# Four graph layers on one core: layer 0's running maxima moved ahead of the last item's products

## The chip, the cores and the metric

## The reference, cut to what matters

Four graph layers run one after the other over 6250 nodes of 128 values and 100000 edges, each followed by an addition of its input and a normalisation. Only the first one, layer 0, is touched. It is an attention over edges with 4 edge types and 4 heads. For each edge a score is computed from the rows of its two nodes, and the scores are turned into weights by a softmax over the edges of one type that end in the same node:

```python
seg = et * N + dst
m = jax.ops.segment_max(alpha, seg, num_segments=n_seg)
a = jnp.exp(alpha - m[seg])
denom = jax.ops.segment_sum(a, seg, num_segments=n_seg)
alpha_n = a / denom[seg]
msg = (xj * alpha_n[..., None]).reshape(-1, H * C)
msg = msg * edge_importance[et][:, None]
out = jax.ops.segment_sum(msg, dst, num_segments=N)
```

## The kernel before, in words

Layer 0 works through *items*. An item holds up to four edges (slots) for each of 128 destination nodes, one node to a partition. Four items, u = 0 to 3, make a *batch*, and two batches, b = 0 and 1 with buffers of their own, make a turn of the loop; k counts the batches, 56 of them here. The softmax is an online one: the sums carried so far are shrunk whenever the running maximum grows, so each batch depends on the one before it.

The engines run their own programs and meet at semaphores:

- GpSimd gathers source rows, 16 indirect DMAs for a batch (`gather`, L991). A buffer is refilled two batches later, item by item, once its products are made (semaphore `prods`).
- VectorE runs, for batch k, in the order that `turn` (L1216) writes out by hand: `weights`; `weigh` of item 0; `carry_on`; `weigh` of items 1 and 2; `scores` of the next batch; `weigh` of item 3; `maxima` of the next batch. It is one queue: whatever stands behind a waiting instruction waits too.
- `scores` (L1100) waits for the gathered rows at L1118 and ends at L1141. `maxima` (L1144) takes running maxima with two scans and writes the shrink arguments; its last instruction, L1157, signals `shr_arg`. `weights` (L1184) waits for ScalarE's answer, `shr_ok`, and multiplies the exponentials by the shrink factors.
- `weigh` (L1160) multiplies gathered rows by weights, two instructions of 128x1024 at L1167, and signals `prods`.
- TensorE adds up an item's products in PSUM with matmuls against the identity: four at L1083, and one at L1090 for the sum carried from the item before. A matmul in fp32 is two entries in the trace, so an item is eight at L1083 and two at L1090.
- `carry_on` (L1177) shrinks the last sum of the batch before for item 0. It waits until TensorE has finished that batch's item 3, `summed`. Between the items of a batch ScalarE does the same (`pass_on`, L1046).
- ScalarE also takes the exponentials of the scores (L1006) and of the shrink arguments (`shrinks`, L1012), and copies finished sums out of PSUM (`keep`).
- SyncE brings in index and item records and stores slot records; nothing of it is touched.

The tables of the next layers start only when layer 0 has ended on all engines, behind a barrier. The flag `ahead` is true for layer 0, which alone calls `attention`.

Of the kernel before, what the change touches and what calls it, by code (L numbers as in the profile page):

```python
# [65 lines left out]
def gnn(nc, xT, src, dst, windows, edges, W0, W0T, attI, attJ, probs, importance, bias0,  # L66
# [24 lines left out]
    with top:  # L91
# [22 lines left out]
        def bc(ap, axis, n):  # L114

            v = ap.unsqueeze(axis)
            shape = list(v.shape)
            shape[axis] = n
            return v.to_broadcast(shape)

        def flat(ap):
            return ap.rearrange("p a c -> p (a c)")
# [741 lines left out]
        def attention(tag, T, table, own, acc, g, prod, zt, last_max):  # L864
# [12 lines left out]
            with ExitStack() as ph:  # L877
# [221 lines left out]
                def _(dve):  # L1099
# [44 lines left out]
                    def maxima(k, b):  # L1144
                        V.tensor_tensor_scan(run_max[:, :, :].rearrange("p l u -> p (l u)"),
                                             lift[:, :, :].rearrange("p l u -> p (l u)"),
                                             item_max[:, :, :].rearrange("p l u -> p (l u)"), 0.0, ALU.add, ALU.max)
                        dve.drain()
                        V.tensor_tensor_scan(flat(last_max)[:, ::-1], lifts[:, 1:][:, ::-1],
                                             flat(run_max[:, :, :])[:, ::-1], 0.0, ALU.add, ALU.max)  # L1150
                        dve.wait_ge(shr_ok, k + 1)
                        V.tensor_tensor(shrink_arg[:, 0, :, 1], run_max[:, :, 0], lift[:, :, 1], ALU.add)
                        V.tensor_copy(shrink_arg[:, 0, :, 2:B + 1], lift[:, :, 2:B + 1])
                        dve.drain()
                        V.tensor_tensor(shrink_arg[:, 1, :, 1:B + 1], item_max[:, :, 1:B + 1], last_max[:, :, 1:B + 1],
                                        ALU.subtract)
                        V.tensor_tensor(shrink_arg[:, 0, :, 1], shrink_arg[:, 0, :, 1], last_max[:, :, 1],  # L1157
                                        ALU.subtract).then_inc(shr_arg, 1)

                    def weigh(k, b, u):  # L1160

                        dve.wait_ge(summed, k * B + u + 1 + (2 if u % 2 else 0))
                        w = wt[b][:, u, :, :]
                        if T > 1:
                            for s in range(0, S, 2):
                                two = slice(s, s + 2)
                                last = V.tensor_tensor(  # L1167
                                    prod[PROD[u]][:, two, :].rearrange("p s (t h c) -> p s t h c", t=T, h=H),
                                    bc(w[:, two, :].rearrange("p s (t h) -> p s t h", t=T), 4, C),
                                    bc(g[b][:, u, two, 0:D].rearrange("p s (h c) -> p s h c", h=H), 2, T), ALU.mult)  # L1170
                        else:
                            last = V.tensor_tensor(prod[PROD[u]][:, :, :].rearrange("p s (h c) -> p s h c", h=H),
                                                   bc(w, 3, C),
                                                   g[b][:, u, :, 0:D].rearrange("p s (h c) -> p s h c", h=H), ALU.mult)
                        last.then_inc(prods, 1)

                    def carry_on(k, b):  # L1177

                        dve.wait_ge(summed, k * B + 4)
                        V.tensor_tensor(carry[0][:, :].rearrange("p (l c) -> p l c", c=C),  # L1180
                                        sums[1 - b][B - 1][:, 0:T * D].rearrange("p (l c) -> p l c", c=C),
                                        bc(shrink[b][:, 0, :, 1], 2, C), ALU.mult).then_inc(carried, 1)

                    def weights(k, b):  # L1184

                        dve.wait_ge(weighed, k + 1)
                        dve.wait_ge(shr_ok, k + 2)
                        dve.wait_ge(kept, k * B + B)
                        V.tensor_tensor(wt[b], sc[b][:, :, :, :],
                                        bc(shrink[b][:, 1, :, 1:B + 1].rearrange("p l u -> p u l"), 2, S), ALU.mult)  # L1190
                        V.tensor_copy(item_z[:, :, 0:1], run_z[1 - b][:, :, B:B + 1])
                        dve.drain()
                        V.tensor_reduce(item_z[:, :, 1:B + 1].rearrange("p l u -> p u l"),
                                        wt[b].rearrange("p u s l -> p u l s"), AX.X, ALU.add)
                        dve.drain()
                        V.tensor_tensor_scan(run_z[b][:, :, :].rearrange("p l u -> p (l u)"),
                                             shrink[b][:, 0, :, :].rearrange("p l u -> p (l u)"),
                                             item_z[:, :, :].rearrange("p l u -> p (l u)"), 0.0, ALU.mult, ALU.add
                                             ).then_inc(z_ok, 1)
# [16 lines left out]
                    def turn(i):  # L1216
                        for b in range(2):
                            k = i * 2 + b
                            if not ahead:
                                scores(i, b)  # L1220
                                maxima(k, b)
                            weights(k, b)
                            weigh(k, b, 0)
                            carry_on(k, b)
                            weigh(k, b, 1)
                            weigh(k, b, 2)
                            if ahead:
                                scores(i + b, 1 - b)
                            weigh(k, b, 3)
                            if ahead:  # L1230
                                maxima(k + 1, 1 - b)

                    with dve.Fori(0, n) as i:
                        turn(i)
# [1489 lines left out]
```

## Time and profile before

| what | value |
|---|---|
| time, median of 3 runs | 8156.89 us (8156.69 to 8159.76) |
| the profiled execution's own time | 8158.53 us |
| its span in the trace | 8156.8 us |
| mean granted TensorE clock over the span | 0.714 |

The span is the time from the first to the last instruction in the trace. Layer 0's loop lies between about 400 and 1630 us of it. Names in rows are the program's tiles with the layer's tag, the engine is PE (TensorE), DVE (VectorE), ACT (ScalarE), POOL (GpSimd) or SP (SyncE), and L1083 is line 1083 of the kernel. In a timeline row the numbers are start and length in us, x2 means two such instructions in a row, and the bracket gives the idle time of the engine ahead of it and what ended it.

### The profile page before, as it was taken

Reading aid. Unit: us, or ns where it says so; the run is one execution under the profiler, and the core shown is the slowest. Engines: PE = TensorE matmul, PEld = TensorE weight load, DVE = VectorE, ACT = ScalarE, POOL = GpSimd, SP = SyncE. Lnnn points to the kernel's source line nnn. Section 1 sums busy time; section 2 is a strip of 40 time slices with the busy share of each in tenths; the row PEclk is TensorE's granted clock in tenths of the full one; section 3 lists DMA queues with packets and bytes.
Section 4 is the critical chain, followed back from the end, with each engine's and each line's share of the span. In section 5 each row is a group of like instructions: output and inputs, shape, how many; then the busy total and the mean of one; then the engine's idle time right before and its main releaser. Section 6 shows DMA issues by size and latency. Waiting matters only on the chain. (4 is left out here: it accounts for less than half of the span.)

```text
span 8156.8 us, 81423 instructions
## 1 busy us (share of the span) xinstructions
PE 4222.6 (52%) x14438; PEld 2666.4 (33%) x14438; DVE 4880.2 (60%) x10888; ACT 1809.6 (22%) x3758; POOL 5749.7 (70%) x5435
## 2 busy tenths in 40 slices
PE   6278888733333433333333334777777755544442
PEld 5233333323332322222222222333334333333331
DVE  7289898766666545555455555665656555544443
ACT  0423333222222312222222223121112111110002
POOL 1577777637777567777577774777777578888886
PEclk8699999956555655555655557999999877755555
DMA  1543434543333334343333333555555534344444
GB/s 49 170 74 74 73 74 73 61 127 108 102 108 108 87 99 110 109 112 108 98 110 110 109 110 101 168 169 167 169 168 167 127 34 36 36 36 36 36 36 96
DMA packets 673822, 804.66 MB, mean 99 GB/s; under 512 B 312241, under 2 KB 513273, under 8 KB 672600
## 3 DMA queue, kind: packets, MB, share of 16 engines
q0 software_dynamic: 317520, 531.92, 32.3%
q1 hardware_dynamic: 313896, 114.11, 5.5%
q10 hardware_dynamic: 42336, 157.90, 5.4%
q8 instruction: 20, 0.33, 0.0%
q14 instruction: 50, 0.41, 0.0%
HBM read 578.06 MB, written 225.40 MB: 99 GB/s over the span
## 5 line engine op out<-in xcount | busy, mean ns | idle before, releaser
L1726 POOL DMA_INDIRECT big<-table_layer,slot_rows_L x2400 | 2297.3, 957 | 907.7 <-issue 766.0
L2486 POOL DMA_INDIRECT sums_by_source<-big,to x800 | 1265.3, 1582 | 279.8 <-issue 208.3
L1745 PE MATMUL own_ps_L<-of_tile_L,big 50*128 50x16 f32 x1224 | 283.2, 369 | 2074.7 <-DVE fade_L L1881 2064.6
L991 POOL DMA_INDIRECT big<-table_layer,idx_L x912 | 896.8, 983 | 330.1 <-issue 295.1
L2054 POOL DMA_INDIRECT big<-table_layer,rec_m x904 | 869.3, 962 | 275.5 <-issue 269.7
L1745 PEld LDWEIGHTS own_ps_L<-of_tile_L,big 50*128 50x128 f32 x1224 | 271.2, 324 | 2148.2 <-issue 2139.6
L2085 PE MATMUL ps<-big,w 128*128 128x512 f32 x1792 | 864.2, 628 | 0.0
L1083 PE MATMUL sums_L<-h,ident 128*128 128x512 f32 x1344 | 641.1, 622 | 299.8 <-DVE h L1167 299.8
L1902 DVE TENSOR_TENSOR_SCAN big<-h,products_L 128x1122 f32<-128x1122 f32 x300 | 747.4, 2491 | 10.3
L1862 DVE TENSOR_TENSOR z_L<-own_ps_L,big 128x64 f32<-128x64 f32 x150 | 39.1, 261 | 1168.3 <-DMA big<-table_layer,slot_rows_L 1168.3
L2294 PE MATMUL psM<-h,big 128*128 x1600 | 378.6, 411 | 625.3 <-issue 625.3
L1737 PE MATMUL psH_L<-w,h 128*128 128x256 f32 x1584 | 667.8, 604 | 0.0
L2146 DVE SCALAR_TENSOR_TENSOR big<-ps,nbb,big 128x128 f32 x1792 | 544.3, 345 | 124.3 <-PE ps L2085 73.0
L1895 DVE TENSOR_TENSOR products_L<-products_L,big 128x512 f32<-128x512 f32 x600 | 613.3, 1066 | 0.0
L2124 DVE TENSOR_TENSOR big<-big 128x256 f32<-128x256 f32 x904 | 325.2, 421 | 480.7 <-DMA big<-table_layer,rec_m 476.4
L2294 PEld LDWEIGHTS psM<-h,big 128*128 128x128 f32 x1600 | 325.6, 301 | 690.5 <-issue 690.5
L2106 ACT ACTIVATE big<-psX,ba 128x512 f32<-128x512 f32 x450 | 284.4, 683 | 1165.3 <-PE psX L2075 1156.8
L1737 PEld LDWEIGHTS psH_L<-w,h 128*128 128x128 f32 x1584 | 487.5, 319 | 111.6
L1083 PEld LDWEIGHTS sums_L<-h,ident 128*128 128x128 f32 x1344 | 257.0, 197 | 671.9 <-issue 503.8
L2085 PEld LDWEIGHTS ps<-big,w 128*128 128x128 f32 x1792 | 348.2, 205 | 357.9 <-issue 357.9
L2075 PE MATMUL psX<-ident,big 128*128 128x128 f32 x1800 | 268.4, 297 | 365.6 <-DVE big L2124 364.7
L2356 ACT ACTIVATE big<-psM 128x512 f32<-128x512 f32 x200 | 119.4, 597 | 1272.7 <-PE psM L2294 841.1
(445 smaller groups left out, 7266.0 us busy)
## 6 DMA issues: line engine op xcount, KB each, us to landing
hidden_edge_parts<-big ACTq DMA_DIRECT2D x72, 768.0 KB
hidden_edge_parts<-big ACTq DMA_DIRECT2D x72, 640.0 KB
big<-table_layer,slot_rows_L POOLq DMA_INDIRECT x2400
h<-in_edges ACTq DMA_DIRECT2D x75, 384.0 KB
h<-in_edges ACTq DMA_DIRECT2D x75, 320.0 KB
table_layer<-xr SPq DMA_DIRECT2D x49, 298.0 KB
big<-table_layer,idx_L POOLq DMA_INDIRECT x912
big<-table_layer,rec_m POOLq DMA_INDIRECT x904
```

Source lines behind the costliest of these rows:

```text
L991: G.indirect_dma_start(out=g[b][:, u, s, :], out_offset=None, in_=table, in_offset=bass.IndirectOffsetOnAxis(ap=at, axis=0)).then_inc(gath ...
L1083: PE.matmul(sums[b][u][:, 0:T * D], ident[:, :], prod[PROD[u]][:, s, :], start=(s == 0), stop=False, skip_group_check=True)
L1726: G.indirect_dma_start(out=ring[b][:, s, :], out_offset=None, in_=tab1_d[l], in_offset=bass.IndirectOffsetOnAxis(ap=at_rows[b][:, s, R_POS ...
L1737: last = PE.matmul(psH[:, c * HID:(c + 1) * HID], eT[b % 2][:, c * P:(c + 1) * P], w1[:, 1, :], start=True, stop=True)
L1745: last = PE.matmul(own_ps[:, c * SLOTS:(c + 1) * SLOTS], own1T[:, c * P:(c + 1) * P], of_tile[b % 2][:, :], start=True, stop=True)
L1895: return V.tensor_tensor(p4[:, c, 0:C, 1:SLOTS + 1], bc(wt[:, hd, :], 1, C), ring[b][:, :, hd * C:(hd + 1) * C].rearrange("p s c -> p c s" ...
L1902: return V.tensor_tensor_scan(flat(tot[b % 2][:, rows_of(f), :]), flat(shrink[:, rows_of(f), :]), flat(prod[:, :, :]), 0.0, ALU.mult, ALU.add)
L2054: G.indirect_dma_start(out=gx[u][:, s, :], out_offset=None, in_=tab2_d, in_offset=bass.IndirectOffsetOnAxis(ap=rec[q][:, a, s * FW + R_POS ...
L2085: last = PE.matmul(ps2[u % 2][:, f * S * P:(f + 1) * S * P], w2[:, k, f * P:(f + 1) * P], h1[u % 2][:, k * S * P:(k + 1) * S * P], start=( ...
L2146: V.scalar_tensor_tensor(t, ps2[u % 2][:, (f * S + s) * P:(f * S + s + 1) * P], nbb[:, f:f + 1], t, ALU.max, ALU.add)
L2294: last = PE.matmul(psM[v][:, s * P:(s + 1) * P], same[v][:, s, :], flat(h[:, ds(js[s], 1), :]), start=True, stop=True)
L2486: G.indirect_dma_start(out=sum_d[s], out_offset=bass.IndirectOffsetOnAxis(ap=to[u][:, s:s + 1], axis=0), in_=msg[u][:, s, :], in_offset=No ...
```

## The change

In `turn`, `maxima` of the next batch now comes ahead of `weigh` of item 3 instead of behind it. Every instruction, wait and signal of both stays what it was.

```diff
                             weigh(k, b, 2)
                             if ahead:
                                 scores(i + b, 1 - b)
-                            weigh(k, b, 3)
                             if ahead:
                                 maxima(k + 1, 1 - b)
+                            weigh(k, b, 3)
```

## Rows read from the trace of the kernel before

**Rows 1.** The page, section 1: each engine's busy time, share of the span, instructions.

```profile
PE 4222.6 (52%) x14438; PEld 2666.4 (33%) x14438; DVE 4880.2 (60%) x10888; ACT 1809.6 (22%) x3758; POOL 5749.7 (70%) x5435
```

**Rows 2.** Waits of VectorE, 430 to 1620 us: total, times, longest.

```profile
DVE z_L L1118 <- DMA big<-table_layer,idx_L: 39.7, 22, 8.2
DVE weights_L L1189 <- ACT shrink_L L1012: 29.6, 55, 0.6
DVE carry_L L1180 <- PE sums_L L1090: 11.6, 10, 1.9
```

**Rows 3.** Timeline, one undisturbed batch: start, length, instruction, count, [idle before <-releaser].

```profile
535.09 1.21 DVE L1167 TENSOR_TENSOR h<-weights_L,big 128x1024 f32<-128x1024 f32 x1
...
536.22 0.31 DVE L1145 TENSOR_TENSOR_SCAN run_max_L<-lift_L,item_max_L 128x80 f32<-128x80 f32 x1
...
536.35 3.70 PE L1083 MATMUL sums_L<-h,ident 128*128 128x512 f32 x8 [1.43 <-DVE h L1167]
...
537.32 0.18 DVE L1157 TENSOR_TENSOR shrink_arg_L<-shrink_arg_L,h 128x16 f32<-128x16 f32 x1
...
538.07 0.64 DVE L1189 TENSOR_TENSOR weights_L<-sc_L,shrink_L 128x256 f32<-128x256 f32 x1 [0.57 <-ACT shrink_L L1012]
...
539.75 2.33 DVE L1167 TENSOR_TENSOR h<-weights_L,big 128x1024 f32<-128x1024 f32 x2
...
539.89 1.02 PE L1090 MATMUL sums_L<-carry_L,ident 128*128 128x512 f32 x2
...
541.99 0.68 DVE L1180 TENSOR_TENSOR carry_L<-sums_L,shrink_L 128x512 f32<-128x512 f32 x1
...
542.21 0.69 PE L1083 MATMUL sums_L<-h,ident 128*128 128x512 f32 x1 [1.29 <-DVE h L1167]
```

**Rows 4.** Timeline of VectorE, item 3's products; then a carry_on that waited.

```profile
554.38 2.35 DVE L1167 TENSOR_TENSOR h<-weights_L,big 128x1024 f32<-128x1024 f32 x2
...
1019.58 0.69 DVE L1180 TENSOR_TENSOR carry_L<-sums_L,shrink_L 128x512 f32<-128x512 f32 x1 [0.79 <-PE sums_L L1090]
```

**Rows 5.** Timeline of TensorE, item 3 after a gap, clock kept.

```profile
721.49 3.70 PE L1083 MATMUL sums_L<-h,ident 128*128 128x512 f32 x8 [2.71 <-DVE h L1167]
...
950.24 3.70 PE L1083 MATMUL sums_L<-h,ident 128*128 128x512 f32 x8 [2.20 <-DVE h L1167]
...
1537.57 3.70 PE L1083 MATMUL sums_L<-h,ident 128*128 128x512 f32 x8 [2.66 <-DVE h L1167]
```

**Rows 6.** Timeline of TensorE, item 3 after a gap, clock fallen.

```profile
1013.28 5.40 PE L1083 MATMUL sums_L<-h,ident 128*128 128x512 f32 x8 [3.26 <-DVE h L1167]
1018.52 1.02 PE L1090 MATMUL sums_L<-carry_L,ident 128*128 128x512 f32 x2
...
1035.58 6.55 PE L1083 MATMUL sums_L<-h,ident 128*128 128x512 f32 x8 [3.16 <-DVE h L1167]
1041.97 1.02 PE L1090 MATMUL sums_L<-carry_L,ident 128*128 128x512 f32 x2
...
1058.07 5.40 PE L1083 MATMUL sums_L<-h,ident 128*128 128x512 f32 x8 [2.20 <-DVE h L1167]
...
1559.88 5.40 PE L1083 MATMUL sums_L<-h,ident 128*128 128x512 f32 x8 [3.31 <-DVE h L1167]
```

**Rows 7.** Two stretches: length, busy time by engine, granted clock, DMA share, GB/s.

```profile
535.00:546.00 11.00, 8.35 (x19) 3.64 (x20) 10.13 (x19) 3.53 (x11) 7.72 (x9) 1.00 0.45 71
1013.20:1019.60 6.40, 6.32 (x11) 2.79 (x12) 4.82 (x14) 1.56 (x6) 4.74 (x6) 0.73 0.27 60
```

**Rows 8.** Timeline of VectorE: first products of item 3, last stall for rows, last products.

```profile
449.47 2.35 DVE L1167 TENSOR_TENSOR h<-weights_L,big 128x1024 f32<-128x1024 f32 x2
...
1612.64 0.49 DVE L1118 TENSOR_TENSOR z_L<-z_L,big 128x320 f32<-128x320 f32 x1 [8.17 <-DMA big<-table_layer,idx_L]
...
1616.51 2.35 DVE L1167 TENSOR_TENSOR h<-weights_L,big 128x1024 f32<-128x1024 f32 x2
```

**Rows 9.** Groups by line, GpSimd, 380 to 1640 us: busy, mean ns, idle before.

```profile
L991 POOL DMA_INDIRECT big<-table_layer,idx_L x912 | 896.8, 983 | 330.1 <-issue 295.1 <-DMA idx_L<-item_records_layer 29.9 <-DVE h L1167 3.0
```

## The prediction

> **What bounds the kernel now.** I read the page's engine totals first, then, for the stretch of layer 0, the waits of VectorE, one undisturbed batch in order of time, every gap ahead of TensorE's item 3, and at last the ends of the stretch. Over the whole span no engine is full: GpSimd is busy 70%, VectorE 60% [rows 1]. So the change has to be priced inside layer 0, the only place that runs these lines.
>
> There VectorE waits little. In 55 batches it waits 29.6 us for the shrink factors, 39.7 us for gathered rows and 11.6 us for TensorE ahead of carry_on [rows 2]. The first of these is what the change can take away: about 0.54 us per batch.
>
> In an undisturbed batch [rows 3], item 3's products end at 536.30 (535.09 + 1.21; call this W). maxima fills VectorE from 536.22 to 537.50, a wait of 0.57 follows, weights starts at 538.07, item 0's products end at 542.08, and carry_on starts at 541.99 without waiting. carry_on needs TensorE's item 3 of the batch that just ended. TensorE begins it at 536.35 and ends it at 540.91: 4.56 us, over with 1.08 us to spare. The next W is 554.38 + 2.35 = 556.73 [rows 4], so the batch takes 20.43 us: 5.69 from W to carry_on and 14.74 from there to the next W. TensorE stands still twice, 1.43 us ahead of item 3 and 1.29 us ahead of item 0 [rows 3].
>
> GpSimd is a second bound close by: 912 gathers (57 batches of 16) take 896.8 us busy and, without two waits for indices of 29.9 together, 300.2 idle, nearly all of it issue time [rows 9]. That is 1197.0 / 57 = 21.0 us per batch. VectorE's mean is no shorter: from the first W of the loop, 451.82, to the last, 1618.86, there are 1167.0 us for 55 batches, 21.22 each [rows 8].
>
> **The change, part by part.** Nothing is added or removed: six instructions move ahead of the two of item 3's products. They issue no DMA and pass none on SP or GpSimd.
>
> *The move itself.* maxima has 1.28 us from first start to last end, less the 0.08 by which neighbours overlap: 1.20 us [rows 3]. These now lie between scores and item 3's products, so carry_on to W becomes 14.74 + 1.20 = 15.94.
>
> *The wait removed.* Once it has the shrink arguments, ScalarE answers within the 0.57 us of this wait [rows 3]; it will have them 2.35 us ahead of W, the length of item 3's products [rows 4]. Unless ScalarE's own queue is late by more than 1.8 us the wait goes to 0; the bounds are 0 and 0.57, and I take 0. The semaphore wait inside maxima is for the shrink of the batch before, long done: free. VectorE goes from W straight into weights and item 0's products: 542.08 − 538.07 = 4.01 us [rows 3].
>
> *What is late next.* TensorE still needs W + 0.05 + 4.56 = W + 4.61, and carry_on starts 0.04 after its end, as it did at 1019.58 in a batch that waited for a sum ended at 1019.54 [rows 4, 6]: W + 4.65. VectorE would be there at W + 3.92. The removed 0.54 comes back as a wait of about 0.7 ahead of carry_on, and queued behind it are the products of items 1 and 2, the scores, maxima and item 3's products. New batch: 4.65 + 15.94 = 20.59 us against 20.43. The gain is gone before anything else is counted, and the loop VectorE, TensorE, VectorE now sets the pace.
>
> *TensorE's gap.* Since item 0's products are ready before item 3 is summed, the 1.29 gap closes and the two gaps become one. In a batch of just this kind TensorE ran items 0 to 2 from 1019.54 to 1032.42 (1035.58 less a gap of 3.16), which is 12.88 us [rows 6]. So the new gap ahead of item 3 is 0.04 + 15.94 + 0.05 − 12.88 = 3.15 us, in every batch. What follows gaps of this size? Of the ten between 2.2 and 3.4 us, four kept the full clock: 2.71, 2.66 and 2.20, and one of 2.35 like them [rows 5]. Six were followed by matmuls at half rate: 3.31, 3.26, 3.16 and 2.20, and two like the last, of 2.21 and 2.22 [rows 6]. The granted clock of such a stretch is 0.73, against 1.00 in the undisturbed batch [rows 7]; the two levels are 2.4 and 1.2 GHz. After the three gaps nearest to mine item 3 takes 6.26 us (1013.28 to 1019.54), 7.41 (1035.58 to 1042.99) and 6.26 again (its eight matmuls take the same 5.40 as the first's), in the mean 6.64: 2.08 more than 4.56, all of it ahead of carry_on.
>
> A page of the Trainium skill speaks against this change: "TensorE: Matmul & The Clock Gate", section "HAM oscillation — how this bites in real kernels", says that bursts of matmuls with waits between them can fall back to the lower clock at each wait and pay the warm-up every time. By that rule every batch starts item 3 at the lower clock, which is the second rival. The trace agrees for six gaps of ten [rows 6] and not for the other four [rows 5].
>
> *The sum.* Let f be the share of batches that fall to half rate. 55 batches take 55 × (20.59 + 2.08 f). To it come 1.20 for the first W and the last stall for gathered rows, 8.17 us at the tail, where GpSimd's stream ends [rows 8], which I leave in place; the other stalls for rows I count as covered, as VectorE falls back and the gathers get ahead. Against 1167.0 that is 1132.45 + 114.4 f + 9.37 − 1167.0 = 114.4 f − 25.2 us. The bounds of f are 0 and 1. The three nearest gaps give 1, but 2.71 held while 2.20 fell, so the gap's length alone does not decide; I take all ten, f = 0.6: +43.4 us. The profiled execution took 8158.53 us, 1.7 beyond its span, in which this stretch lies, and 1.6 over the median of the three runs (8156.89); so 8202 by its own time, and 8200 by the median. Zero in that formula is f = 0.22; below it GpSimd's pace takes over as the floor, and the time stays where it is. The measurement tells changes of about 0.2%, 16 us, from none; that needs f = 0.36.
>
> GpSimd gathers into item 3's buffer two batches later, and waits for its products, which now come 1.2 us later within a batch. Its idle time is nearly all issue, with 3.0 us on VectorE [rows 9], so this is worth nothing as long as GpSimd trails; once it has got ahead it waits on VectorE, and then the slower loop is what it follows. A gather delayed by this is late for scores one batch on, bounded by 1.2 us for a batch and covered by the same lead.
>
> **The rivals.**
>
> *The clock holds* (30%). The gap falls in the gentle way of 2.71 and 2.66 in most batches. Then 20.59 is under GpSimd's 21.0 mean, both keep step, and the time is that of before plus the 1.20 of the first batch: 8158. For it: four gaps of ten. Against it: nothing above 2.71 held. It decides from f below 0.36. This is the case on the other side.
>
> *The clock falls in every batch* (18%). f = 1: +89 us; with 7.41 each time instead of 6.64, 55 × 0.77 = 42 more: 8246 to 8288. For it: the nearest three. Against it: 2.71 and 2.66.
>
> *The wait is simply saved* (5%). 55 × 0.54 = 30 us less: 8127. It needs item 3 summed within 3.8 us of W, where full clock gives 4.6, and a GpSimd that speeds up as well.
>
> My forecast, f between 0.36 and 0.9, has the remaining 47%; its own range is 8173 to 8235.
>
> **How the numbers follow.** Likeliest: f = 0.6, 8200. Slower by over 0.2%: 47 + 18 = 65%. Within: 30%. Faster: 5%. The range starts at 8152, so that the case of a holding clock is in, and ends at 8255, which leaves out the upper part of the second rival: about 16% outside.
>
> **What would show it.** The wait ahead of weights gone (29.6 to about 0). A wait ahead of carry_on in nearly every batch, from 0.7 us with the clock up to 2.5 or more with it down; 55 times instead of 10. Item 3's first matmul after one gap near 3.15, none ahead of item 0. A mean clock in the stretch under before's. Stalls for gathered rows nearly gone but for the tail. Wrong would be: TensorE's item 3 at 4.56 throughout, no wait ahead of carry_on, or a change of time outside layer 0.

## The result, and the profile after

The change makes the kernel slower: 8275.60 us (8270.17 to 8297.75) against 8156.79 (8147.66 to 8159.76), a ratio of 1.0152 [1.0141, 1.0164]. The forecast was 8200 with a range of 8152 to 8255. The sign was right; the size lies above the range, inside the second rival (8246 to 8288), which had 18%.

The profiled execution took 8280.84 us with a span of 8279.1, 122.3 more than before. From the first W to the last there are now 1293.5 us for 55 batches, 23.52 each, against 1167.0 and 21.22: +126.4. The first W is 0.9 later, and what follows TensorE's last matmul of layer 0 is 4.7 us shorter. So all of the loss lies in layer 0's loop.

The page's engine totals after, to be read beside [rows 1]:

```profile
PE 4333.7 (52%) x14438; PEld 2713.0 (33%) x14438; DVE 4879.5 (59%) x10888; ACT 1799.2 (22%) x3758; POOL 5751.0 (69%) x5435
```

No count changed, and VectorE, ScalarE and GpSimd are as busy as they were. TensorE alone is busier, by 111.1 us, with the same 14438 instructions: the same matmuls take longer.

The waits of VectorE from 430 to 1760 us (total, times, longest), beside [rows 2]:

```profile
DVE carry_L L1180 <- PE sums_L L1090: 192.8, 55, 3.9
DVE z_L L1118 <- DMA big<-table_layer,idx_L: 11.4, 2, 6.4
```

The wait ahead of weights is gone from the list. The one ahead of carry_on comes in every batch, 3.5 us in the mean, against 10 times and 11.6 us. The stalls for rows have almost gone.

One batch of after as a timeline (start, length, instruction, count, [idle before <-releaser]), beside [rows 3, 4]; the last rows are from another batch and from the end of the loop:

```profile
450.38 2.35 DVE L1167 TENSOR_TENSOR h<-weights_L,big 128x1024 f32<-128x1024 f32 x2
...
804.75 0.95 POOL L991 DMA_INDIRECT big<-table_layer,idx_L  x1 [0.30 <-issue]
...
805.23 0.14 DVE L1135 TENSOR_TENSOR spot_L<-rec_L 1x4 int32<-1x4 int32 x1
805.29 0.39 DVE L1137 COPY tile_L<-rec_L 1x4 int32<-1x4 int32 x1
...
807.79 0.18 DVE L1157 TENSOR_TENSOR shrink_arg_L<-shrink_arg_L,h 128x16 f32<-128x16 f32 x1
...
807.88 2.35 DVE L1167 TENSOR_TENSOR h<-weights_L,big 128x1024 f32<-128x1024 f32 x2
...
808.39 0.33 ACT L1012 ACTIVATE shrink_L<-shrink_arg_L 128x160 f32<-128x160 f32 x1
...
810.15 0.63 DVE L1189 TENSOR_TENSOR weights_L<-sc_L,shrink_L 128x256 f32<-128x256 f32 x1
...
810.29 6.73 PE L1083 MATMUL sums_L<-h,ident 128*128 128x512 f32 x8 [3.43 <-DVE h L1167]
...
811.02 0.94 POOL L991 DMA_INDIRECT big<-table_layer,idx_L  x1 [2.83 <-DVE h L1167]
...
811.67 2.33 DVE L1167 TENSOR_TENSOR h<-weights_L,big 128x1024 f32<-128x1024 f32 x2
...
816.85 1.02 PE L1090 MATMUL sums_L<-carry_L,ident 128*128 128x512 f32 x2
...
817.91 0.69 DVE L1180 TENSOR_TENSOR carry_L<-sums_L,shrink_L 128x512 f32<-128x512 f32 x1 [3.91 <-PE sums_L L1090]
...
831.76 2.35 DVE L1167 TENSOR_TENSOR h<-weights_L,big 128x1024 f32<-128x1024 f32 x2
...
1240.11 5.16 PE L1083 MATMUL sums_L<-h,ident 128*128 128x512 f32 x8 [3.17 <-DVE h L1167]
1245.11 1.02 PE L1090 MATMUL sums_L<-carry_L,ident 128*128 128x512 f32 x2
...
1738.77 0.49 DVE L1118 TENSOR_TENSOR z_L<-z_L,big 128x320 f32<-128x320 f32 x1 [6.39 <-DMA big<-table_layer,idx_L]
...
1743.84 2.35 DVE L1167 TENSOR_TENSOR h<-weights_L,big 128x1024 f32<-128x1024 f32 x2
```

Read it from W at 810.23. ScalarE has answered at 808.72, so weights starts without a wait and item 0's products end at 814.00. TensorE has stood still for 3.43 us, once, and its eight matmuls for item 3 take 6.73 us, not the 3.70 of [rows 3]. The sum ends at 817.87, and VectorE waits 3.91 us for it. The next W is 834.11, 23.88 us after this one: 7.68 to carry_on, 16.20 from there to W.

Counted over the whole timeline, item 3 is at half rate in 56 of 56 batches; before, it was in 11. The loop has two lengths. In 40 of 55 batches item 3 takes 7.1 to 7.6 us and a batch about 23.89, as this one does: gap 3.42, item 3 7.60. In 15 item 3 takes 6.02 and 6.26 in turn after a gap of 3.17, and a batch 22.06 and 22.31; the matmuls at 1240.11 are one case, and the last of the 15 has the stall of 6.39 for rows on top.

Windows of after (length; busy time of PE, PEld, DVE, ACT, POOL; granted clock, DMA share, GB/s), beside [rows 7]: the whole loop, then the shown batch from W to carry_on, and from there to the next W.

```profile
451.80:1746.20 1294.40, 1103.30 (x2200) 466.39 (x2200) 1035.36 (x1871) 356.05 (x1047) 862.26 (x872) 0.87 0.39 65
...
810.20:817.90 7.70, 7.61 (x11) 3.29 (x12) 3.66 (x7) 0.89 (x4) 5.36 (x6) 0.60 0.27 63
817.90:834.10 16.20, 12.85 (x30) 5.33 (x29) 15.24 (x29) 5.63 (x16) 10.50 (x11) 0.98 0.35 65
```

The clock is low (0.60, near the 1.2 GHz level) in the 7.7 us in which VectorE waits for TensorE, and back at 0.98 for items 0 to 2. The same loop of before:

```profile
451.80:1618.90 1167.10, 991.74 (x2200) 417.94 (x2200) 1034.41 (x1872) 366.28 (x1045) 857.25 (x872) 0.98 0.43 72
```

TensorE has 111.6 us more of busy time in the loop, and VectorE 1.0.

GpSimd's gathers from 380 to 1760 us (busy, mean ns, idle before), beside [rows 9]:

```profile
L991 POOL DMA_INDIRECT big<-table_layer,idx_L x912 | 901.8, 989 | 450.6 <-issue 274.4 <-DVE h L1167 151.1 <-DMA idx_L<-item_records_layer 23.8
```

GpSimd now waits 151.1 us for VectorE's products, against 3.0. That made it the main suspect beside the clock: a buffer that comes free later could also stretch the loop.

### The profile page after: what moved, and what is told of

The parts are those of the page before. It is cut to its first block and busy times, and to the rows that moved or that the text cites. A ratio compares the mean times of both kernels' runs of the same rounds, so it can differ in the third digit from the quotient of the medians.

```text
span 8279.1 us, 81423 instructions
## 1 busy us (share of the span) xinstructions
PE 4333.7 (52%) x14438; PEld 2713.0 (33%) x14438; DVE 4879.5 (59%) x10888; ACT 1799.2 (22%) x3758; POOL 5751.0 (69%) x5435
## 3 DMA queue, kind: packets, MB, share of 16 engines
q0 software_dynamic: 317520, 531.92, 31.8%
## 5 line engine op out<-in xcount | busy, mean ns | idle before, releaser
L1083 PE MATMUL sums_L<-h,ident 128*128 128x512 f32 x1344 | 760.0, 718 | 315.2 <-DVE h L1167 315.2
L1083 PEld LDWEIGHTS sums_L<-h,ident 128*128 128x128 f32 x1344 | 304.9, 232 | 738.2 <-issue 496.8
```

What stands on the lines that cost most here:

```text
L1083: PE.matmul(sums[b][u][:, 0:T * D], ident[:, :], prod[PROD[u]][:, s, :], start=(s == 0), stop=False, skip_group_check=True)
```

## The experiments

The theory: the single gap of about 3.2 us makes TensorE start item 3 at half rate, and carry_on waits for it. The rival: item 3's buffer comes free 1.2 us later, and GpSimd is held up. In the edits, a *filler* is a matmul of the identity with a constant tile into PSUM that item 3 then overwrites, put ahead of TensorE's wait for the products. An item 3 is called *low* where its matmuls start at half rate. A "..." in an edit or between rows stands for further lines.

**Keep TensorE busy in the gap.** Three fillers of 512 columns ahead of item 3.

```diff
+ if u == B - 1:
+     pe.wait_ge(kept, (i * 2 + b) * B + u + 2 + 2 * B - APART[u])
+     for _ in range(3):
+         PE.matmul(sums[b][u][:, 0:T * D], ident[:, :], flat(rhs0[:, :, :])[:, 0:T * D],
+                   start=True, stop=True, skip_group_check=True)
  pe.wait_ge(prods, (i * 2 + b) * B + u + 1 + 2 * B)
- pe.wait_ge(kept, (i * 2 + b) * B + u + 2 + 2 * B - APART[u])
+ if u < B - 1:
+     pe.wait_ge(kept, (i * 2 + b) * B + u + 2 + 2 * B - APART[u])
```

> The changed order, with three matmuls of no use (a constant tile into the PSUM bank that item 3 is about to overwrite) ahead of TensorE's wait for item 3's products. Clock theory (the loss is TensorE's lower clock after the one long gap): the gap ahead of item 3's own matmuls falls from 3.4 to about 0.6 us, the granted clock stays at 1.00, item 3 takes 4.56 us, the wait ahead of carry_on is about 0.7 us instead of 3.9, a batch takes 20.6 us, the time is 8150 to 8172 us. GpSimd theory (the loss is that GpSimd gets item 3's buffer 1.2 us later in each batch): nothing changes for GpSimd, the time stays above 8250.

Measured: 8163.32 us (8159.84 to 8168.15), ratio 1.0010 [1.0000, 1.0019]. A batch as a timeline:

```profile
804.76 2.74 PE L1082 MATMUL sums_L<-rhs,ident 128*128 128x512 f32 x6
808.35 3.70 PE L1088 MATMUL sums_L<-h,ident 128*128 128x512 f32 x8 [0.85 <-DVE h L1172]
...
812.95 0.69 DVE L1185 TENSOR_TENSOR carry_L<-sums_L,shrink_L 128x512 f32<-128x512 f32 x1 [0.87 <-PE sums_L L1095]
```

With the gap at 0.85 item 3 takes 3.70 + 0.90 again, and carry_on waits 0.87, near the 0.7 forecast for a clock that holds. Item 3 is low in 5 batches of 56, and all five follow gaps of 3.0 to 8.9 us, in which VectorE had waited for rows. Work that computes nothing brings back 112 of the 119 us, and GpSimd's waits for VectorE's products fall to 5.5 us with its code untouched: they followed from the slow loop and did not make it. Its buffer comes free as late as in after, so a late buffer does not stretch the loop.

**Make only the buffer late.** The order of before, but GpSimd's refill of item 3's buffer also waits for the end of maxima; ScalarE's count of that signal is shifted by one to match.

```diff
+ if u == B - 1:
+     pool.wait_ge(shr_arg, i * 2 + b + 1)
...
- act.wait_ge(shr_arg, k + 1)
+ act.wait_ge(shr_arg, k + 2)
...
+ dve.sem_inc(shr_arg, 1)
```

> The order of before, but GpSimd's gather into item 3's buffer waits for the end of maxima behind item 3's products as well, which is 1.2 us later, as late within a batch as in the changed kernel. Clock theory: TensorE is not touched; 8150 to 8172. GpSimd theory: the buffer's delay alone gives the loss, about 8276.

Measured: 8157.00 us, ratio 1.0000 [0.9991, 1.0010]. GpSimd waits 6.7 us on the products, against 3.0. The GpSimd rival falls. Item 3 is low in 13 batches of 56 here, and single gaps of 3.21 and 3.62 kept the clock:

```profile
1039.23 3.70 PE L1085 MATMUL sums_L<-h,ident 128*128 128x512 f32 x8 [3.62 <-DVE h L1169]
```

**Move only the two scans.** The shrink arguments go back behind item 3's products.

```diff
...
  if ahead:
-     maxima(k + 1, 1 - b)
+     scans(k + 1, 1 - b)
  weigh(k, b, 3)
+ if ahead:
+     arguments(k + 1, 1 - b)
```

> Only the two scans of the maxima go ahead of item 3's products, the shrink arguments stay behind. Clock theory: item 3's products come 0.7 us later instead of 1.2, VectorE reaches carry_on after TensorE's item 3 if the clock holds, and the idle time of TensorE is in two pieces, about 0.4 ahead of item 0 and 2.3 ahead of item 3; with the clock up a batch takes 20.45 us and the time is 8150 to 8172; should the clock fall in most batches all the same, 22 us and 8220 to 8245. GpSimd theory: the delay of the buffer is 0.7 of 1.2, so 0.7/1.2 of the 119 us: about 8226 whatever the clock does.

Measured: 8154.17 us, ratio 0.9998 [0.9988, 1.0007]. TensorE's idle time stays in two parts. Item 3 is low in 10 of 56, each time after a gap of 2.58 us or more and never after the usual 2.06:

```profile
804.95 3.70 PE L1083 MATMUL sums_L<-h,ident 128*128 128x512 f32 x8 [2.06 <-DVE h L1169]
...
810.18 3.69 PE L1083 MATMUL sums_L<-h,ident 128*128 128x512 f32 x8 [0.67 <-DVE h L1169]
```

So 0.6 us more ahead of item 3's products cost nothing; the wait for the shrink stays at 29.6 us. No version in this study was faster than before by more than the measurement can tell.

**Fillers in the kernel before.** Two of them, to see whether the 11 low batches there cost anything.

```diff
+ if u == B - 1:
...
+     for _ in range(2):
+         PE.matmul(sums[b][u][:, 0:T * D], ident[:, :], flat(rhs0[:, :, :])[:, 0:T * D],
...
```

> The order of before with two matmuls of no use in TensorE's gap ahead of item 3. Clock theory: the lower clock after late batches goes, and with it the 11.6 us of waiting ahead of carry_on; GpSimd's stream bounds what comes of it: 8143 to 8157. If the matmuls cost something themselves (they delay item 3 by 0.3 us where the gap is 1.4, inside 1.1 us of slack): no more than 0.2% above before, 8157 to 8172.

Measured: 8164.60 us, ratio 1.0009 [1.0000, 1.0019]. Low batches fall from 11 to 6 and the wait at carry_on from 11.6 to 4.7 us, but the stalls for rows rise from 39.7 to 56.0. GpSimd's gathers:

```profile
L991 POOL DMA_INDIRECT big<-table_layer,idx_L x912 | 903.4, 991 | 330.6 <-issue 296.1 <-DMA idx_L<-item_records_layer 23.5 <-DVE h L1172 6.4
```

Busy and idle time of this stream are 1234.0 us together, 7.1 more than in [rows 9], and the loop is 7.3 us longer. What TensorE gives back, VectorE waits out for GpSimd: the kernel before stands on the floor of its gathers.

**No copy beside a gather.** In the shown batch the one-partition copy at L1137 takes 0.39 us and ends at 805.68, 0.02 before the gather that began at 804.75. In 38 of 56 batches it is held so; in the other 18 it takes 0.15. Item 3's products stand behind it, so the hold lengthens the loop by 0.25. Here it is written as a maximum of the record with itself, an instruction of two inputs like its neighbour at L1135, which ran beside the same gather in 0.14.

```diff
- V.tensor_copy(tile[b][:, :], rec[b][0:1, :, R_J])
+ V.tensor_tensor(tile[b][:, :], rec[b][0:1, :, R_J], rec[b][0:1, :, R_J], ALU.max)
```

> The changed order, with the copy of four tile numbers in scores (which the trace shows held from 0.15 to 0.39 us until a GpSimd instruction ends) made by a two-input instruction instead. Clock theory with the held copy as the cause of the wider gap: the gap ahead of item 3 is 3.17 instead of 3.42 us in nearly all batches, item 3 takes 6.0 to 6.3 instead of 7.6 us, a batch 22.2 instead of 23.9 us, the time is 8190 to 8215. If the copy does not matter (another instruction is held in its place, or the length of the low clock has another cause): 8265 to 8290. GpSimd theory: no change from the changed kernel, 8270 to 8298.

Measured: 8211.59 us (8208.15 to 8215.93), ratio 1.0070 [1.0053, 1.0086]. Timeline of TensorE, two batches:

```profile
900.31 5.40 PE L1083 MATMUL sums_L<-h,ident 128*128 128x512 f32 x8 [3.17 <-DVE h L1167]
...
922.61 5.17 PE L1083 MATMUL sums_L<-h,ident 128*128 128x512 f32 x8 [3.17 <-DVE h L1167]
```

Item 3 is low in 56 of 56, now at 6.02 and 6.26 in turn, and 50 of 55 batches take 22.0 to 22.4 us. The copy is worth 64 us, over half of the loss, though its holds sum to about 9 us (38 times 0.24). The rest, 55.8 us above before's own median, is the low clock with the copy free. In the kernel with three fillers the copy is held too (0.39 us in the batch shown), and a batch takes 20.86 us where it is held against 20.61 where it is not, no more than the hold itself: the hold costs more than its length only together with the low clock.

**The gap at 2.3 us.** The kernel without the copy, with one filler of 512 columns.

> The changed order without the held copy, with one matmul of no use ahead of the wait for item 3's products, so that the gap ahead of item 3 is about 2.3 instead of 3.2 us. If the clock falls after such a gap in every batch as it does at 3.2, the time stays at 8208 to 8216; if it falls in none, 8155 to 8170 as with three such matmuls. The kernel before had both at gaps of 2.2 to 2.35 (3 fell, 2 held), so something between, 8170 to 8195, is the likeliest.

Measured: 8163.49 us, ratio 1.0009 [1.0000, 1.0019]; low in 11 of 56. Four of the 11 follow the usual gap of 2.3 to 2.4, and after none of these four is the next batch low; the other seven follow gaps over 3, in which VectorE had waited for rows. Of the gaps of that size two, 3.08 and 3.24, kept the clock. The usual case, and the 3.24:

```profile
913.08 3.70 PE L1088 MATMUL sums_L<-h,ident 128*128 128x512 f32 x8 [2.30 <-DVE h L1172]
...
1040.13 3.70 PE L1088 MATMUL sums_L<-h,ident 128*128 128x512 f32 x8 [3.24 <-DVE h L1172]
```

**The gap at 2.7 us.** The same with one filler of 256 columns.

> As the run with one matmul of no use, but of half the width, so that the gap ahead of item 3 is about 2.7 us. If the share of batches in which the clock falls grows with the gap: between the run at 2.3 and the run at 3.2, 8185 to 8212. If 2.7 holds the clock, as it did twice in the kernel before: 8155 to 8170.

Measured: 8211.54 us, ratio 1.0071 [1.0055, 1.0086]; low in 53 of 56.

```profile
515.98 3.70 PE L1088 MATMUL sums_L<-h,ident 128*128 128x512 f32 x8 [2.73 <-DVE h L1172]
...
536.57 5.40 PE L1088 MATMUL sums_L<-h,ident 128*128 128x512 f32 x8 [2.73 <-DVE h L1172]
...
910.47 0.59 PE L1082 MATMUL sums_L<-rhs,ident 128*128 128x256 f32 x2
913.79 5.18 PE L1088 MATMUL sums_L<-h,ident 128*128 128x512 f32 x8 [2.72 <-DVE h L1172]
```

In before, single gaps of 2.71 and 2.66 had held [rows 5]. In a loop that has such a gap in every batch, 53 of 56 do not. The first batch is low after a stall for rows, the next three keep the clock, and from the one at 536.57 on all 52 are low. Size alone does not decide, then; from the second low batch on, each is followed by another. 0.4 us of gap, or half a filler, is worth 48 us, and the time is that of a gap of 3.17 (8211.59).

**Is the long batch set by the gap or by VectorE's way?** Two kernels. First, after with its copy, and one filler of 256 columns to shorten the gap:

> The changed kernel with its held copy, and one matmul of no use of half the width, so that the gap ahead of item 3 is about 3.0 instead of 3.4 us. If the gap's length decides: item 3 takes 6.0 to 6.3 instead of 7.6 us in most batches, a batch 22.2 to 22.5 us, the time is 8205 to 8230. If the held copy has a price of its own: above 8250.

Measured: 8271.76 us, ratio 1.0130 [1.0109, 1.0151]. The gap is 2.99, and item 3 still takes 7.60:

```profile
819.91 6.74 PE L1088 MATMUL sums_L<-h,ident 128*128 128x512 f32 x8 [2.99 <-DVE h L1172]
826.49 1.02 PE L1095 MATMUL sums_L<-carry_L,ident 128*128 128x512 f32 x2
```

A gap shorter than the 3.17 of the kernel without the copy pays the higher price. Here, too, four gaps of 2.74 near the start keep the clock, and after the first one that does not all are low. Second, the kernel without the copy, with an idle instruction on VectorE close behind the place of the hold (a maximum of the item maxima with themselves):

```diff
+ dve.drain()
+ V.tensor_tensor(im, im, im, ALU.max)
  dve.drain()
```

> The changed order without the held copy, with one small two-input instruction more in scores (the maximum of a tile with itself, about 0.3 us with its drain), which changes no value. If the length of TensorE's gap is what the held copy cost, the gap is about 3.45 us again, item 3 takes 7.6 us, a batch 23.9 us, and the time is back at 8265 to 8300, some 50 us more than the instruction's own 55 x 0.3 = 17 us. If the copy cost something of its own (its hold on GpSimd), only the 17 us are added to 8212: 8222 to 8235.

Measured: 8305.07 us, ratio 1.0180 [1.0163, 1.0197]. From carry_on to W it is 16.30 us instead of 15.94, and 51 of 55 batches are back at 23.8 to 23.95. One gap of 3.52 early in the loop kept the clock, and all 54 batches behind it are low:

```profile
472.15 3.70 PE L1083 MATMUL sums_L<-h,ident 128*128 128x512 f32 x8 [3.52 <-DVE h L1169]
...
802.43 6.64 PE L1083 MATMUL sums_L<-h,ident 128*128 128x512 f32 x8 [3.53 <-DVE h L1169]
...
826.31 6.64 PE L1083 MATMUL sums_L<-h,ident 128*128 128x512 f32 x8 [3.51 <-DVE h L1169]
```

So it is VectorE's way that counts, and the copy only by its length.

**Longer still.** The same with two such instructions.

> As the run before it with one instruction of 0.3 us more in scores, but two of them, so VectorE's way from carry_on to the end of item 3's products is 0.3 us longer again. If the batch has settled at 23.9 us, whatever TensorE's gap is (2.99, 3.42 and 3.52 us gave the same), item 3 gets shorter by what VectorE takes longer, 7.2 instead of 7.5 us, and the time is that of the run with one instruction, 8300 to 8310. If item 3 has a fixed price of 7.5 us after a long gap, the batch is 24.2 us and the time 8318 to 8326.

Measured: 8306.23 us, ratio 1.0184 [1.0167, 1.0201]. The way is 16.87 and the gap 4.1, yet a batch takes 23.90 in the median, between 23.7 and 24.0 in nearly all (item 3 of two batches in a row):

```profile
809.65 6.08 PE L1083 MATMUL sums_L<-h,ident 128*128 128x512 f32 x8 [4.10 <-DVE h L1171]
...
833.54 6.08 PE L1083 MATMUL sums_L<-h,ident 128*128 128x512 f32 x8 [4.08 <-DVE h L1171]
```

0.57 us more on VectorE's way cost nothing, because item 3 gives back as much: 6.93 instead of 7.50.

**A better order?** The kernel without the copy, with two fillers, and item 2's products moved ahead of carry_on so that VectorE has work while TensorE sums item 3. The counts that GpSimd and TensorE wait for follow the new order.

```diff
...
  weigh(k, b, 0)
+ weigh(k, b, 2)
  carry_on(k, b)
  weigh(k, b, 1)
- weigh(k, b, 2)
```

> The changed order without the held copy, in addition item 2's products ahead of carry_on and item 1's behind it (item 2's buffer is free, so VectorE has 2.3 us more work before it needs TensorE's item 3), and two matmuls of no use in TensorE's gap. VectorE should wait neither for the shrink factors nor ahead of carry_on: its own work is then about 19.8 us a batch instead of 20.4. If VectorE's loop was what set the pace of the kernel before, 55 x 0.6 us are saved and the time is about 8120. If GpSimd's stream of gathers is the floor (it ran from 400 to 1604 us of the kernel before with no more than its issue gaps between instructions, but for nine pauses), VectorE waits for gathered rows instead and the time is 8143 to 8158.

Measured: 8186.50 us, ratio 1.0042 [1.0029, 1.0056], above both figures expected. The wait at carry_on falls to 9.2 us, as meant, but VectorE then waits for rows, and the gathers themselves are longer. The row of VectorE's waits:

```profile
DVE z_L L1123 <- DMA big<-table_layer,idx_L: 110.7, 47, 9.9
```

GpSimd's group of gathers in the same kernel (busy, mean ns, idle before):

```profile
L991 POOL DMA_INDIRECT big<-table_layer,idx_L x912 | 928.6, 1018 | 329.2 <-issue 287.8 <-DMA idx_L<-item_records_layer 23.7 <-DVE h L1172 17.7
```

GpSimd is busy 928.6 us against 896.8 before [rows 9]: 31.8 more, about the whole loss of 32. The gathers that take over 1.05 us are 185 of 912, against 94 in before. Why more of them lengthen under this order was not settled.

## Why the prediction was right in sign and short in size

**The wait removed: right.** 29.6 us became 0.

**What is late next: right.** carry_on waits in 55 batches of 55. Where the clock is up the wait is 0.87, against a forecast of 0.7; at half rate 2.35 to 3.92, where the text had 2.5 or more.

**TensorE's gap: right** at the copy's short length: 3.17 against 3.15, none ahead of item 0, 15.94 from carry_on to W. Where the copy is held they are 3.42 and 16.20.

**The share f: this step failed.** It was taken as 0.6 from ten gaps between 2.2 and 3.4, and it is 1. Two things were wrong in it. The gap forecast was 3.15, and averaging in the ones at 2.2 and 2.35 mixed another size into the sample. And the ten came from a loop in which such a gap is the exception. The three nearest had all fallen, but nearness in size alone would not have been safe either: in before and the six runs in which a gap above 3 us comes only now and then, 16 gaps of 3.0 to 3.7 us were followed by a low item 3 and 7 were not. In the loops that repeat a gap of 2.7 or more, every batch behind the first low one (leaving out the one at the loop's start) is low: 52 at 2.7 without the copy, 51 at 2.7 to 3.0 with it, all 56 at 3.17. A share taken from single gaps did not carry over to a loop. This is the second rival, and the rule of the Trainium skill quoted for it ("TensorE: Matmul & The Clock Gate", section "HAM oscillation — how this bites in real kernels") describes what happened in the loop: after fell back in 56 batches of 56. For the single gaps of 3.0 to 3.7 the traces agree with it in 16 cases of 23. "The clock holds" had 30% and was wrong.

**The price of a low batch: mis-sized both ways.** The mean of three cases was 6.64 for item 3, so 2.08. In the 15 shorter batches it is 22.18 − 20.59 = 1.59. In the 40 longer ones it is 23.89 − 20.59 = 3.30: 3.04 for item 3 and 0.26 for a longer way of VectorE. The sum by steps is then 55 × 20.59 + 15 × 1.59 + 40 × 3.30 = 1288.3 us, and with the 6.2 by which the stall at the tail lengthens the last batch 1294.5, against 1293.5 measured. With f = 1 and the shorter price alone it would have been 1132.5 + 87.5 + 6.2 = 1226; the held copy makes the remaining 67, near the 64 that its removal gave back. That the time lies inside the second rival's range is partly luck: its prices were 2.08 and 2.85, and the two measured ones are neither, but average 2.83.

**The unpriced term.** VectorE's way was summed from durations as they stood in one batch, the copy's 0.15 among them. It had not been asked whether the new order would put that copy late into a gather; in after 38 of the 56 copies end with the gather beside them, in before 8. The rival had its upper end from one case at 7.41, so the size was in the rows [rows 6]; its condition was not known.

**GpSimd: right.** Its later buffer is worth nothing, as the late-buffer kernel shows, and it waits on VectorE because the loop is slow. **The tail stall** was left at 8.17 and is 6.39.

Open: what decides whether a single gap is followed by a low item 3, and why the loop, once item 3 is low in every batch, settles at 22.06 and 22.31 in turn or at 23.9. The runs show only that VectorE's way selects between the two.

## What to carry to other kernels

Removing a short wait from one engine can merge two short idle times of another into one long one; price what that gap does to the other engine's clock, in every turn of the loop, before counting the gain. Do not take its price from a mean over single cases: in this kernel single gaps of 3.0 to 3.7 us cost the clock in 16 cases of 23, and a gap of 3.17 in every batch cost it in all 56. In a loop where two engines wait on each other, a quarter of a microsecond on the common way can move the whole loop to another length, so look at each short instruction for what it may run beside.

## What the runs showed of the hardware

**The loop's length jumps.** Four kernels (after, the shorter gap with the copy, and one and two idle instructions) have ways of VectorE of 16.20, 16.21, 16.30 and 16.87 us and gaps of 2.99 to 4.1, and batches of 23.89 or 23.90 in the median of all four. TensorE's item 3 takes up the difference.

**A copy is held late in a gather, and only there.** Of the copies at L1137 in after, the 38 that began 0.54 to 0.56 us after the start of a gather took 0.38 to 0.40 and ended with it, to 0.02; the one that began at 0.39 took 0.15, and so did all that began ahead of a gather or met none. The copies at L1153 that began at 0.14 to 0.47 took 0.17 or 0.18. The Trainium skill ("SBUF — State Buffer", section "SBUF: two separate sides") says that VectorE in a two-port mode and GpSimd take a shared pair of ports exclusively, whoever comes first, for the whole of the instruction. That the copy waits for the gather's end agrees with it, if this copy runs in such a mode, which no run here shows; that copies begun in a gather's first half microsecond are not held does not, and here the measurement decides. In before the same hold fell mostly on another copy, L1191, with 0.30 to 0.37 us in 39 batches of 55: the kernels differ in which copy meets the late part of a gather.
